# Gate and up products in 16 bits, weight waits per chunk, and softmax normalised before its transpose

### What does this kernel compute?

```python
q = (x @ Wq).reshape(B, L, H, hd).transpose(0, 2, 1, 3)     # H = 16, hd = 32
k = (x @ Wk).reshape(B, L, 1, hd).transpose(0, 2, 1, 3)
v = (x @ Wv).reshape(B, L, 1, hd).transpose(0, 2, 1, 3)
q = apply_rope(q, ROPE_DIMS)                                # 16 of 32 dims
k = apply_rope(k, ROPE_DIMS)
allowed = (i - j >= 0) & (i - j < 128)
scores = jnp.einsum('bhqd,bkd->bhqk', q, k[:, 0]) * scale + mask
attn = jax.nn.softmax(scores, axis=-1)
out = jnp.einsum('bhqk,bkd->bhqd', attn, v[:, 0])
x = _layernorm(x + out.transpose(0, 2, 1, 3).reshape(B, L, D) @ Wo + bo)
# _quantized_matmul(x, w, s) = (x @ float8_e4m3(w)) * s;  gate_w, up_w 512 x 1536, down_w 1536 x 512
gate = jax.nn.silu(_quantized_matmul(x, gate_w, gate_scale))
up = _quantized_matmul(x, up_w, up_scale)
x = _layernorm(x + _quantized_matmul(gate * up, down_w, down_scale))
```

### What does the change do?

- The rounded gate and up weights are kept in bf16 and the activations that meet them in f16 (high and low part, scaled by 2^11), where all were fp32r. The number of matmuls stays. The down product is as before.
- Gate, up and down products of group 0 wait for their own chunk. The first rounds follow lists of their own (FIRST). Stage has 8 slots and magic 3, apart from the MLP's buffers. A chunk's final multiply moves from VectorE to GpSimd.
- The softmax scale is folded into the query weights. Exp runs head by head: the negated maximum is its bias and the sum its accumulated output. The subtraction on GpSimd and the sum on VectorE go.
- VectorE takes a quarter's reciprocals (128 x 4), and GpSimd multiplies the probabilities by them before their transpose. The transposes of the widened reciprocals (RT), their copy, and the multiply of the output (O1) go.
- The repeated ORDER lists are new, with ages up to 2 where they were up to 5; the weight chunks stand in FIRST alone.

```diff
+WEIGHT_SCALE = (1.0, 1.0, SCALE, 1.0)
...
+X_SCALE = 2.0 ** 11
...
-RING = 4
-MAGICS = 2
-
-
...
+FIRST = {
+    "tensor": """
+        XT:0 KV:0 KT:0 Q.0:0 QT.0.0:0 QT.0.1:0 QT.0.2:0 QT.0.3:0 S.0.0:0 S.0.1:0 S.0.2:0 S.0.3:0 PT.0.0:0 Q.1:0
+        PT.0.1:0 PT.0.2:0 PT.0.3:0 QT.1.0:0 QT.1.1:0 QT.1.2:0 QT.1.3:0 S.1.0:0 PV.0:0 S.1.1:0 S.1.2:0 WO.0:0 S.1.3:0
...
-ONCE = ("C", "W", "SW")
+ONCE = ("C", "L", "W", "WE", "WA", "SW")
...
-        gate_q, up_q = sb("gate_q", [P, IC, DC, P], F32R), sb("up_q", [P, IC, DC, P], F32R)
+        gate_q, up_q = sb("gate_q", [P, IC, DC, P], BF16), sb("up_q", [P, IC, DC, P], BF16)
...
-        stage = sb("stage", [P, RING + MAGICS, 512])
-        magic = stage[:, RING:, :]
-        mlp_tmp = stage[:].rearrange("p r n -> p (r n)")
+        stage, magic = sb("stage", [P, RING, 512]), sb("magic", [P, MAGICS, 512])
+        mlp_tmp = sb("mlp_tmp", [P, 6 * T + TILES * D])
...
+        x1t_hi, x1t_lo = sb("x1t_hi", [P, DC, T], F16), sb("x1t_lo", [P, DC, T], F16)
...
-        def run(eng, order, step):
+        def run(eng, name, step):
+
+            order = order_of(name)
 
             def peeled(n):
                 for age, s in order:
-                    if 0 <= n - age < (1 if s[0] in ONCE else GROUPS):
+                    if 0 <= n - age < GROUPS:
                         step(s, (None, n - age))
 
-            for n in range(BEFORE):
+            for group, s in steps_of(FIRST[name]):
+                step(s, (None, group))
+            for n in range(RAMP, BEFORE):
                 peeled(n)
             with eng.Fori(0, PAIRS) as j:
                 for n in (BEFORE, BEFORE + 1):
                     for age, s in order:
-                        if s[0] not in ONCE:
-                            step(s, (j, n - age))
+                        step(s, (j, n - age))
             for n in range(BEFORE + 2 * PAIRS, GROUPS + AGES - 1):
                 peeled(n)
 
@@ -369,8 +425,8 @@
             return down_q[:, i, :] if kind == 2 else (gate_q, up_q)[kind][:, i, :, :].rearrange("p c n -> p (c n)")
...
-                    wait(pe, exp_done, g, 4 * a + r + 1)
+                    wait(pe, normalised, g, 4 * a + r + 1)
...
-                elif what == "RT":
-
-                    a, = args
-                    wait(pe, recip_done, g, a + 1)
-                    wait(pe, pt_split, g, 4 * a + 4)
-                    for c in range(HQ):
-                        last = nc.tensor.transpose(bank_c[:, c * P:(c + 1) * P],
-                                                   recip_w[:, c, :, :].rearrange("p r n -> p (r n)"), ident[:])
-                    last.then_inc(rt_full[0], 1)
...
-                    if off == 0 and reg is None and i == 0 and u == 0:
-                        pe.wait_ge(quantised[0], CHUNKS)
+                    if off == 0 and reg is None:
+                        pe.wait_ge(quantised[0], 3 * i + u + 1)
...
+                    if off == 0 and reg is None:
+                        pe.wait_ge(quantised[0], 3 * i + 3)
...
-                    wait(act, sub_done, g, 4 * a + r + 1)
-                    q4 = prob_of[a][:, HQ * r:HQ * r + HQ, :].rearrange("p h n -> p (h n)")
-                    nc.scalar.activation(q4, q4, ACT.Exp, scale=SCALE).then_inc(exp_done[0], 1)
+                    wait(act, max_done, g, 4 * a + r + 1)
+                    for h in range(HQ * r, HQ * r + HQ):
+                        last = nc.scalar.activation(prob_of[a][:, h, :], prob_of[a][:, h, :], ACT.Exp,
+                                                    bias=top[:, h:h + 1], accum_out=total_of[a][:, h:h + 1])
+                    last.then_inc(exp_done[0], 1)
...
-                    wait(act, o_scaled, g, a + 1)
+                    wait(act, pv_done, g, a + 1)
                     wait(act, wo_full, g, a)
-                    nc.scalar.activation(o_hi[:], o_f[:], ACT.Copy).then_inc(o_hi_done[0], 1)
+                    nc.scalar.activation(o_hi[:], bank_d, ACT.Copy, scale=1 / P_SCALE).then_inc(o_hi_done[0], 1)
...
-                                         turned[:, a, :].rearrange("p (c n) -> p c n", c=DC),
-                                         ACT.Copy).then_inc(x1t_hi_done[0], 1)
+                                         turned[:, a, :].rearrange("p (c n) -> p c n", c=DC), ACT.Copy,
+                                         scale=X_SCALE).then_inc(x1t_hi_done[0], 1)
...
-                if what == "W":
+                if what == "WE":
 
                     k, = args
-                    if k >= 2:
-                        w = stage[:, (k - 2) % RING, :]
-                        dve.wait_ge(taken[0], k - 1)
-
-                        nc.vector.tensor_scalar(chunk_dst(k - 2), w, OVER, OVER_BACK, ALU.mult,
-                                                ALU.mult).then_inc(quantised[0], 1)
-                    if k < CHUNKS:
-                        w, t = stage[:, k % RING, :], magic[:, k % MAGICS, :]
-                        dve.wait_ge(chunk_in[k % RING][0], 16 * (k // RING + 1))
-                        nc.vector.tensor_scalar(t.bitcast(I32), w.bitcast(I32), EXP_BITS, None,
-                                                ALU.bitwise_and).then_inc(expo_done[0], 1)
-                    if 1 <= k <= CHUNKS:
-                        w, t = stage[:, (k - 1) % RING, :], magic[:, (k - 1) % MAGICS, :]
-                        dve.wait_ge(magic_done[0], k)
-                        nc.vector.tensor_tensor(w, w, t, ALU.add).then_inc(added[0], 1)
+                    dve.wait_ge(chunk_in[k % RING][0], 16 * (k // RING + 1))
+                    if k >= MAGICS:
+                        dve.wait_ge(taken[0], k - MAGICS + 1)
+                    nc.vector.tensor_scalar(magic[:, k % MAGICS, :].bitcast(I32), stage[:, k % RING, :].bitcast(I32),
+                                            EXP_BITS, None, ALU.bitwise_and).then_inc(expo_done[0], 1)
+                elif what == "WA":
+                    k, = args
+                    w, t = stage[:, k % RING, :], magic[:, k % MAGICS, :]
+                    dve.wait_ge(magic_done[0], k + 1)
+                    nc.vector.tensor_tensor(w, w, t, ALU.add).then_inc(added[0], 1)
                 elif what == "SW":
                     n, = args
                     hi, lo, src = attention_weights[n]
                     dve.wait_ge(w_hi[0], n + 1)
...
-                    nc.vector.tensor_reduce(top[:, HQ * r:HQ * r + HQ], p4, AX_X, ALU.max).then_inc(max_done[0], 1)
-                elif what == "SUM":
+                    nc.vector.tensor_reduce(top[:, HQ * r:HQ * r + HQ], p4, AX_X, ALU.max,
+                                            negate=True).then_inc(max_done[0], 1)
+                elif what == "R":
                     a, r = args
                     wait(dve, exp_done, g, 4 * a + r + 1)
-                    if r == 0:
-                        wait(dve, recip_done, g, a - 1)
-                    nc.vector.tensor_reduce(total_of[a][:, HQ * r:HQ * r + HQ], prob_of[a][:, HQ * r:HQ * r + HQ, :],
-                                            AX_X, ALU.add).then_inc(sum_done[0], 1)
-                elif what == "R":
-                    a, = args
-                    wait(dve, sum_done, g, 4 * a + 4)
-                    wait(dve, rt_full, g, a)
-                    nc.vector.reciprocal(recip[:], total_of[a][:]).then_inc(recip_own[0], 1)
-                    wait(dve, recip_own, g, a + 1)
-                    nc.vector.tensor_copy(recip_w[:], recip[:].rearrange("p (r c) -> p c r", c=HQ).unsqueeze(3)
-                                          .broadcast_to([P, HQ, NQ, HD])).then_inc(recip_done[0], 1)
+                    nc.vector.reciprocal(recip_of[a][:, HQ * r:HQ * r + HQ],
+                                         total_of[a][:, HQ * r:HQ * r + HQ]).then_inc(recip_done[0], 1)
                 elif what == "PT":
                     a, r = args
                     wait(dve, pt_hi_done, g, 4 * a + r + 1)
...
-                elif what == "O1":
-                    a, = args
-                    wait(dve, rt_copied, g, a + 1)
-                    wait(dve, pv_done, g, a + 1)
-                    nc.vector.tensor_tensor(o_f[:], bank_d, recip_t[:], ALU.mult).then_inc(o_scaled[0], 1)
...
-                    nc.vector.tensor_tensor(o_lo[:], o_f[:], o_hi[:].bitcast(F32), ALU.subtract).then_inc(o_split[0], 1)
+                    nc.vector.scalar_tensor_tensor(out=o_lo[:], in0=bank_d, scalar=1 / P_SCALE, in1=o_hi[:].bitcast(F32),
+                                                   op0=ALU.mult, op1=ALU.subtract).then_inc(o_split[0], 1)
...
-                    if 1 <= k <= CHUNKS:
-                        w, t = stage[:, (k - 1) % RING, :], magic[:, (k - 1) % MAGICS, :]
-                        pool.wait_ge(added[0], k)
-                        nc.gpsimd.tensor_tensor(w, w, t, ALU.subtract).then_inc(taken[0], 1)
+                    w, t = stage[:, k % RING, :], magic[:, k % MAGICS, :]
+                    pool.wait_ge(added[0], k + 1)
```

(126 more changed lines are left out.)

92 lines of the change are left out of this document (38 added, 54 removed).

### Where does the old version spend its time?

The page is one execution under the profiler, slowest core; times in us unless marked ns, Lnnn a source line. Parts: engine busy times, 40 slices in busy tenths (PEclk is TensorE's granted clock), DMA queues, the critical chain, the costliest instruction groups (busy, mean ns, idle before and its releaser), DMA issues.

```text
span 1208.7 us, 22874 instructions
## 1 busy us (share of the span) xinstructions
PE 1100.4 (91%) x8097; PEld 947.2 (78%) x8097; DVE 974.9 (81%) x1797; ACT 602.9 (50%) x1165; POOL 554.6 (46%) x702
## 2 busy tenths in 40 slices
...
DMA packets 30497, 31.48 MB, mean 26 GB/s; under 512 B 6680, under 2 KB 19376, under 8 KB 30384
## 3 DMA queue, kind: packets, MB, share of 16 engines
...
## 4 chain that ended last, share of the span: by engine, by line
PE 57%; DVE 20%; issue 11%; POOL 8%; ACT 2%; DMA 1%; SPq 0%; DVEq 0%; POOLq 0%; ACTq 0%
PE gu L594 9%; PE gu L595 9%; PE down L606 8%; PE turned L552 6%; PE pair L520 4%; POOL q_part L987 3%; DVE prob L801 3%; PE pair L508 3%; PE turned L533 2%; DVE ptc L830 2%; PE turned L448 2%; DVE pt L823 2%; PE turned L450 2%; PE turned L449 2%; POOL rstd L934 2%
## 5 line engine op out<-in xcount | busy, mean ns | idle before, releaser
L1002 POOL TENSOR_TENSOR hid_lo<-stage,hid_hi 128x256 fp32r<-128x256 f32 x192 | 145.3, 757 | 385.3 <-ACT hid_hi L715 385.2
L594 PE MATMUL gu<-x1t_hi,gate_q 128*128 128x256 f32 x768 | 197.8, 291 | 1.0 <-DVE x1t_lo L868 0.5
L594 PE MATMUL gu<-x1t_hi,up_q 128*128 128x256 f32 x768 | 192.8, 284 | 0.0
L595 PE MATMUL gu<-x1t_lo,up_q 128*128 128x256 f32 x768 | 190.1, 281 | 0.0
L595 PE MATMUL gu<-x1t_lo,gate_q 128*128 128x256 f32 x768 | 189.8, 281 | 0.0
L606 PE MATMUL down<-down_q,hid_hi 128*128 128x512 f32 x384 | 158.5, 413 | 3.1 <-issue 3.1
L606 PE MATMUL down<-down_q,hid_lo 128*128 128x512 f32 x384 | 151.7, 395 | 0.0
L673 ACT ACTIVATE prob<-pair,pos 128x512 f32<-128x512 f32 x128 | 88.1, 688 | 121.8 <-PE pair L520 121.1
L993 POOL TENSOR_TENSOR prob<-prob,top 128x512 f32<-128x512 f32 x128 | 138.0, 1093 | 20.3 <-DVE top L804 20.1
L594 PEld LDWEIGHTS gu<-x1t_hi,gate_q 128*128 128x128 f32 x768 | 144.6, 188 | 2.4 <-DVE x1t_lo L868 0.9
L594 PEld LDWEIGHTS gu<-x1t_hi,up_q 128*128 128x128 f32 x768 | 144.5, 188 | 1.6 <-issue 0.8
...
## 6 DMA issues: line engine op xcount, KB each, us to landing
...
```

The costliest lines, as they stand in the source:

```text
L594: nc.tensor.matmul(gu[:, i % 2, u, :], w[:, i, c, :], x1t_hi[:, c, :], start=(c == 0), stop=False)
L595: last = nc.tensor.matmul(gu[:, i % 2, u, :], w[:, i, c, :], x1t_lo[:, c, :], start=False, stop=(c == DC - 1))
L1002: nc.gpsimd.tensor_tensor(hid_lo[:, i % HID, :], hid_t[:, i % 2, :], hid_hi[:, i % HID, :].bitcast(F32), ALU.subtract).then_inc(hid_split[ ...
```

### How long did it take before?

| kernel before | value |
|---|---|
| device time, median of 3 | 1206.37 us |
| profiled execution: own time, span | 1210.54 us, 1208.7 us |
| busy TensorE, VectorE, ScalarE, GpSimd | 1100.4, 974.9, 602.9, 554.6 us |
| mean granted TensorE clock | 0.963 |
| GpSimd, one chunk's subtraction (L945), x36 | 1.40 us |
| VectorE, one chunk's add, mask and final multiply | 0.71, 0.49, 0.42 us |
| ScalarE, exp of a quarter (L679), x128 | 0.63 us |
| GpSimd, subtraction of the maximum (L993), x128 | 1.09 us |
| VectorE, sum of a quarter (L810) | 0.68 us |

### What did the forecast say?

The prediction took TensorE to bound the kernel once running. Its three terms gave 80 us, less 5 us for the longer way to the transposes: 1206 - 80 + 5 is 1131; forecast 1130 us, 8 in 10 between 1100 and 1162.

### Did it help?

Change in run time: -4.6%.

The kernel after takes 1152.93 us (median, 1145.59 to 1153.66) against 1206.16 us: a ratio of 0.954, 95% interval 0.951 to 0.958, or 53 us faster. The profiled execution took 1145.59 us, with a span of 1143.8 us. It had a mean granted clock of 0.969 where the others (1152.7 to 1153.7 us) had 0.962 or 0.963, and the profiled one of the kernel before (1210.54 us, 0.963) was among its longer ones, so the spans differ by 64.9 us where the medians differ by 53.

What follows compares the result with a forecast made beforehand.

Steps and rivals of the forecast that it cites:

- other engines have room: In stretch 400:800 TensorE is busy 391.14 of 400 us, VectorE 334.73, so only shortening TensorE's stream shortens the time.
- Term 1: Gate and up products in 16 bits: 9 or 10 ns less on each of 3072 matmuls, about 28 us gained.
- Term 2: The transposes of the reciprocals leave TensorE: 0.53 us, 32 times, 17 us gained.
- Term 3: Start: group 0 no longer waits for all 36 chunks; TensorE does some 35 us more work by 162 us.
- The longer way to the transposes: Before each probability transpose: four exps for one, a reciprocal and a GpSimd multiply; 5 us taken off the gain.

### Why was the prediction right in its range and 23 us too low at its centre?

The forecast was 1130 us (1100 to 1162), faster; the kernel took 1153 us against 1206, a gain of 53 us where 76 were expected.

The main cause of the gain: in the running part, which TensorE bounds, a group of 256 tokens takes 63.95 us instead of 67.21, and the start is some 30 us shorter. Of the 3.26 us a group, 2.65 are work that left TensorE's stream (it is busy 63.67 us for 66.32) and 0.61 are waits that closed (it is idle 0.28 us for 0.89). Three of the changes were priced by the period of a group: the 16-bit products alone on the old kernel gave 0.77 us, the transposes of the reciprocals put back cost 0.86, and as much VectorE work as its sums of the probabilities had been (8 reductions of 0.66 us a group) put back cost 1.75. They come to 3.38 us, near the 3.26, though each is taken from one kernel.

The forecast gave nothing for the third, which is the largest: with it put back the kernel takes 1184 us, 31 us more. It is worth that only together with the other two. In the old kernel TensorE was idle 0.89 us a group, so VectorE's relief by itself could have given no more than that; behind the shortened stream, the work put back left TensorE idle 1.55 us a group. The new repeated order of the steps was never run with the old work, so its share is open.

- **The step that failed: "other engines have room".** VectorE was busy 335 of 400 us while TensorE was busy 391, and from that I took TensorE's stream as the only bound. VectorE's mean share hid that its answers to the scores and transposes came late. With the 16-bit products alone, TensorE was busy 1.29 us a group less, but idle 0.52 us more, most of it behind VectorE, and a group got only 0.77 us shorter.
- **Term 1, 16-bit products, 28 us.** The rate was nearly right: starts 0.109 us apart where they were 0.118. The term was mis-sized: alone on the old kernel the 16-bit products gave 12 us, 0.8 us a group instead of 1.8. Half of the lack is the longer waits, and for the other half, in TensorE's busy time, no run shows the cause. With VectorE relieved, TensorE's work counts in full, as the transposes show; that the 16-bit products then give their 1.8 us was not tried.
- **Term 2, the reciprocals' transposes, 17 us.** Right: as many transposes put back cost 15.8 us.
- **Term 3, the start, 35 us.** The sum was about right (32 us by group 2 between the two profiled executions), its mechanism only in part. By 162 us TensorE had been busy 21 us longer than before (103 for 82), not 35. A start read from one execution is good to some 6 us: two runs of the old order with like times had group 2's output product at 249.2 and 255.0 us, at granted clocks of 0.79 and 0.74 in the first 162 us. The wait for all 36 chunks, which I took for the cost of the start, held TensorE for 0.47 us. The waits per chunk alone, in the old order, gave nothing that can be measured; the gain came with the new first lists, or with the work moved in them. I expected the first gate product near 105 us and it came at 121.7. The written order held work back before: TensorE waited 23.6 us at the very start for VectorE to split the first activations behind the weights' steps, and at most 2.5 us there after. The waits of TensorE in 0:162, before,

```profile
PE pair L476 <- DVE xt_lo L753: 25.9, 2, 23.6
PE pair L520 <- DVE prob L801: 16.2, 6, 5.3
```

  and after:

```profile
PE pair L582 <- DVE prob L847: 7.9, 4, 2.7
...
PE pair L538 <- DVE xt_lo L799: 3.1, 2, 2.5
```

- **The longer way to the transposes, 5 us taken off.** Too small: without the GpSimd multiplies the kernel takes 1138 us, 14.5 us less by the medians and 8.0 between two executions at like clocks; a group takes 0.78 us less.
- **What the forecast didn't have: the loop.** The pipeline is shorter, so the loop runs 6 passes where it ran 4, and each of its 5 turns stops TensorE for 2.5 us and more (3 turns before, with 1.0 us at the pause that the profile names). The turns cost 17.6 us in the kernel after and 7.4 us before. Written out, the same steps take 1130.1 us, 22.8 less by the medians and 16.0 between two executions at like clocks.

That the time fell in the range is in part luck: the relief of VectorE, worth up to 31 us, and the loop's turns, which take 16 to 23, were both left out, and they work against each other.

Prices put on the whole time don't add up to 53 us and need not, since each change alters what the others meet. What the longer ScalarE work (four exps and four accumulator reads a quarter) costs was not tried by itself.
